# The seam between a quantised map and an attention: the first scale from row maxima, and a new order of the second pass and of the attention's start

### What is the reference?

```python
def quant_act_uint8(x):
    s = jnp.maximum(jnp.max(x), 1e-8) / 255.0          # one scale for the whole tensor
    return jnp.clip(jnp.round(x / s), 0.0, 255.0) * s, s
def quant_linear(x, w, b):                             # weights: int8 per output channel; bias rounded
    xq, s_in = quant_act_uint8(x)
    ...
# layer 1, feed-forward: h = relu(quant_linear(ln(x), w1, b1)); x = x + tanh(gate) * quant_linear(h, w2, b2)
# layer 2, attention:    x = x + tanh(gate) * (softmax(q k^T / sqrt(8)) v) @ Wo.T, q from ln(x), k and v from ctx
```

### What was edited?

The map's first scale is the maximum of the normalised x. It is now taken from the row maxima of x itself, from which each row's mean is subtracted and which are multiplied by its inverse deviation; the normalisation, transposes and copy of the last group stand inside the first pass. In the second pass the order of statistics, normalisations, queries and outputs is another; queries of groups 0 and 1, scores of batches 0 and 1 and their negated maxima stand in it, and in front of the attention's steps the shifted scores of batch 0 and the scores of batch 2. The queries of groups 2 and 3 stand two steps later than before. Clears of parts and values go from GpSimd to ScalarE in part, and the set-up of one weight of the last layer stands between the two passes.

```diff
     def front_vector(self, dve, s):
+        n = self.at(s, 4)
+        if n is not None:
+            dve.tensor_reduce(self.seen[:, GB * n:GB * n + GB], self.x[:, GB * n:GB * n + GB, :], AX.X, ALU.max).then_inc(self.seen_ready, 1)
         n = self.at(s, 5)
-        if n is not None:
-            reach(dve, self.turned, n - 1)
...
-        n = self.at(s, 6)
-        if n is not None:
-            dve.wait_ge(self.xt_ready, n + 1)
-            dve.tensor_reduce(self.seen[:, n:n + 1], self.x_t[:, GT * n:GT * n + GT], AX.X, ALU.max).then_inc(self.seen_ready, 1)
+        if n is not None and n + 1 < GROUPS:
+            self.front_rows(dve, n)
...
     def vector(self, dve):
         M, FT = self.MAGIC, self.FT
+        dve.wait_ge(self.norm.ready, GROUPS)
         dve.wait_ge(self.seen_ready, GROUPS)
+        dve.tensor_tensor(self.seen[:], self.seen[:], self.norm.mv[:, :, 0], ALU.subtract).then_inc(self.seen_ready, 1)
+        dve.wait_ge(self.seen_ready, GROUPS + 1)
+        dve.tensor_tensor(self.seen[:], self.seen[:], self.norm.rstd[:], ALU.mult).then_inc(self.seen_ready, 1)
+        dve.wait_ge(self.seen_ready, GROUPS + 2)
         dve.tensor_reduce(self.local[:, 0:1], self.seen[:], AX.X, ALU.max).then_inc(self.local_ready, 1)
...
             if n == 1:
+                self.front_rows(dve, GROUPS - 1)
...
-            if n == GROUPS - 1:
-                heads.row_maxima(dve, 0, 0)
+            if n == 5:
+                heads.queries_rest(dve, 0)
             if n > 0:
                 self.scaled_rows(dve, n - 1)
-            if n in (1, 4, 6):
-                self.stats(dve, {1: 0, 4: 1, 6: 2}[n])
             if n == 2:
+                self.stats(dve, 0)
+            if n == 3:
+                self.stats(dve, 1)
                 heads.normalise(dve, 0)
-            if n == 5:
-                heads.queries_rest(dve, 0)
+            if n == 6:
+                heads.normalise(dve, 1)
+        heads.row_maxima(dve, 0, 0)
         heads.row_maxima(dve, 0, 1)
+        heads.row_maxima(dve, 1, 0)
         self.scaled_rows(dve, GROUPS - 1)
-        heads.normalise(dve, 1)
+        heads.queries_rest(dve, 1)
+        heads.row_maxima(dve, 1, 1)
...
+    def second_tensor(self, pe):
...
-                    if n == 5:
-                        heads.turn_rows(pe, 0)
-                    if n > 1:
-                        outputs(n - 2)
+                if n > 1 and n != 6 and f == 1:
+                    outputs(n - 2)
             if n == 5:
+                heads.turn_rows(pe, 0)
+            if n == 6:
                 heads.queries(pe, 0)
-        outputs(GROUPS - 2)
+                outputs(4)
+        outputs(6)
+        heads.turn_rows(pe, 1)
         pe.wait_ge(self.u_ready, self.UNITS)
         heads.scores(pe, 0, 0)
-        outputs(GROUPS - 1)
+        heads.queries(pe, 1)
         heads.scores(pe, 0, 1)
+        outputs(7)
+        heads.scores(pe, 1, 0)
...
             @block.scalar
-                m1.scalar(act)
+                m1.first_scalar(act)
+                tail.setup_scalar_centred(act)
+                a.clear_parts_scalar(act, 1)
+                m1.second_scalar(act)
+                a.take_rows(act, 1)
+                act.wait_ge(m1.again, m1.UNITS)
+                a.clear_values_scalar(act, 1)
+                a.take_queries(act, 1)
                 act.wait_ge(m1.hq_ready, GROUPS)
-                a.clear_parts_scalar(act, 2)
                 for s in range(7, a.STEPS):
                     if s == 8:
                         act.wait_ge(m1.y_ready, GROUPS)
-                    a.scalar(act, s, 5 if s == 8 else None)
+                    a.scalar(act, s, QUERIES_AT.get(s))
+                    if 8 <= s < 12:
+                        a.clear_quarter_scalar(act, 2, s - 8)
...
             @block.tensor
-                pe.wait_ge(tail.kept, 3)
-                m1.tensor(pe)
-                for s in range(7, a.STEPS):
-                    if s == 9:
-                        pe.wait_ge(m1.y_step, GROUPS)
-                    a.tensor(pe, s, 5 if s == 8 else None)
+                m1.first_tensor(pe)
+                tail.setup_centred(pe)
+                m1.second_tensor(pe)
                 pe.wait_ge(tail.kept, 3)
+                a.turn_negatives(pe, 0)
+                a.shifted(pe, 0, 0)
+                a.scores(pe, 1, 1)
+                a.scores(pe, 2, 0)
+                a.scores(pe, 2, 1)
+                pe.wait_ge(m1.y_step, GROUPS)
+                for s in range(9, a.STEPS):
+                    a.tensor(pe, s, QUERIES_AT.get(s))
...
-STATS_AGAIN_AT = {7: 3, 8: 4, 13: 5, 15: 6, 19: 7}
-NORM_AGAIN_AT = {10: (3, 5), 18: (5, 7), 22: (7, 8)}
+QUERIES_AT = {9: 0, 11: 9, 13: 0, 15: 13}
+CUTS_AT = {10: 0, 12: 10, 14: 0, 16: 14}
+ROWS_AT = {11: 0, 12: 0, 13: 11, 14: 12}
+STATS_AGAIN_AT = {8: 2, 10: 3, 13: 4, 17: 5, 21: 6, 24: 7}
+NORM_AGAIN_AT = {9: (2, 3), 12: (3, 4), 14: (4, 5), 18: (5, 6), 22: (6, 7), 25: (7, 8)}
```

More of the change, by code:

```diff
@@ L211, in normalise @@
             last.then_inc(self.xn_ready, 1)
[L213 to L220, removed]
-        last.then_inc(self.parts_clear[i], 1)
@@ L223, in clear_parts_scalar, with clear_parts @@
[L223 to L229, removed]
+    def clear_parts(self, pool, i):
+        pool.memset(self.parts_t[i][:].bitcast(F32), 0.0).then_inc(self.parts_clear[i], 1)
@@ new lines, in clear_side, with clear_parts_scalar @@
+    def clear_side(self, pool, i, side):
+        for r in range(0, self.PAIRS, 2):
+            last = pool.memset(self.parts_t[i][:, side, r:r + 2].bitcast(F32), 0.0)
+        last.then_inc(self.parts_clear[i], 1)
+    def clear_parts_scalar(self, act, i):
+        flat = self.parts_t[i][:].rearrange("p s r t -> p (s r t)").bitcast(F32)
+        act.activation(flat, self.g["ident"][:, 0:1].to_broadcast([128, 2 * self.PAIRS * GT // 2]), ACT.Copy,
+                       scale=0.0).then_inc(self.parts_clear[i], 1)
@@ new lines, in clear_quarter_scalar, with clear_values_scalar @@
+    def clear_quarter_scalar(self, act, i, quarter):
+        r = self.PAIRS // 2 * (quarter % 2)
+        flat = self.parts_t[i][:, quarter // 2, r:r + self.PAIRS // 2].rearrange("p r t -> p (r t)").bitcast(F32)
+        act.activation(flat, self.g["ident"][:, 0:1].to_broadcast([128, self.PAIRS * GT // 4]), ACT.Copy,
+                       scale=0.0).then_inc(self.parts_clear[i], 1)
+    def clear_values_scalar(self, act, i):
+        pairs = self.v_aug[i][:].rearrange("t b (p a) e -> t (b p) (a e)", a=2)
+        ones = self.g["ones_bf"][:, 0:1].unsqueeze(2).to_broadcast([128, GB * self.PAIRS, 8])
+        zeros = self.g["ident"][:, 0:1].unsqueeze(2).to_broadcast([128, GB * self.PAIRS, 32])
+        act.activation(pairs[:, :, 16:48], zeros, ACT.Copy, scale=0.0)
+        act.activation(pairs[:, :, 8:16], ones, ACT.Copy)
+        act.activation(pairs[:, :, 56:64], ones, ACT.Copy)
@@ L231, in clear_values @@
     def clear_values(self, eng, i):
         pairs = self.v_aug[i][:].rearrange("t b (p a) e -> t (b p) (a e)", a=2)
[L233 to L239, removed]
+        eng.memset(pairs[:, :, 16:48], 0.0).then_inc(self.v_clear, 1)
         eng.memset(pairs[:, :, 8:16], 1.0).then_inc(self.v_clear, 1)
@@ L346, in scores, with shifted, turn_negatives @@
         last.then_inc(self.s_ready, 1)
+    def shifted(self, pe, n, half):
+        j4 = n % GB
+        pt, neg, pick = self.parts_t[n // GB % 3], self.negmax_t[n % 2], self.g["pick"]
+        if half == 0:
+            pe.wait_ge(self.neg_taken, n + 1)
+        reach(pe, self.probs_ready, 2 * n + half)
+        for j in range(4):
+            p = 4 * half + j
+            for a in range(2):
+                lo = 64 * a
+                pe.matmul(self.ps_e[:, a, j], pt[lo:lo + 64, 1, p, T * j4:T * j4 + T],
+                          pt[lo:lo + 64, 0, p, T * j4:T * j4 + T], start=True, stop=False)
+            for a in range(2):
+                lo = 64 * a
+                last = pe.matmul(self.ps_e[:, a, j], pick[lo:lo + 64, p], neg[lo:lo + 64], start=False, stop=True)
+        last.then_inc(self.e_ready, 1)
+    def turn_negatives(self, pe, n):
+        pe.wait_ge(self.negmax_ready, n + 1)
+        reach(pe, self.out_n_ready, n - 2)
+        reach(pe, self.neg_taken, n)
+        pe.transpose(self.ps_neg, self.negmax[n % self.BUFS][:].rearrange("t a r -> t (a r)"),
+                     self.g["ident_bf"][:]).then_inc(self.neg_turned, 1)
     def row_maxima(self, dve, n, half):
@@ L368, in sync @@
             if n < 3:
-                sp.wait_ge(self.parts_clear[n], 1)
+                sp.wait_ge(self.parts_clear[n], (2, 1, 4)[n] if self.ahead else 1)
             reach(sp, self.e_ready, 8 * (n - 2))
@@ L404, in cut_q, with negate @@
         pool.tensor_tensor(parts[:, 2], self.q_left[:], parts[:, 1], ALU.subtract).then_inc(self.q_cut, 1)
-    def gpsimd(self, pool, s):
+    def negate(self, pool, n):
+        neg, m, r = self.negmax[n % self.BUFS], self.rowmax[n % self.BUFS], self.maxrest[n % self.BUFS]
```

(190 more changed lines are left out.)

7 lines of the change are left out of this document (4 added, 3 removed).

### Where does the old version spend its time?

How to read it: one execution, slowest core, us unless ns; L and a number is a source line. 1 busy time by engine, 2 the same in 40 slices (tenths; PEclk the granted TensorE clock), 3 DMA queues, 4 the chain that set the end, 5 groups by cost and what they waited for, 6 DMA issues and landing times.

```text
span 796.4 us, 20872 instructions
## 1 busy us (share of the span) xinstructions
PE 702.0 (88%) x7961; PEld 489.4 (61%) x7966; DVE 563.3 (71%) x1431; ACT 410.4 (52%) x748; POOL 409.0 (51%) x918
## 2 busy tenths in 40 slices
PE   6689999998999999999799787758999998598884
PEld 2366667775666666666578653535666766477663
DVE  4788777866677766666358778777888885557663
ACT  5366777664222222222276368746677676355551
POOL 6977555753003201011356477488466655478863
PEclk9799999999999999999999987869999999889997
DMA  5855333104443234433012034205323310001101
GB/s 149 217 160 191 110 105 86 45 3 108 109 107 86 50 81 109 107 71 64 14 41 67 1 99 152 72 24 147 96 82 100 101 32 2 15 14 54 54 18 37
DMA packets 64323, 63.27 MB, mean 79 GB/s; under 512 B 4625, under 2 KB 54497, under 8 KB 63969
## 3 DMA queue, kind: packets, MB, share of 16 engines
q1 hardware_dynamic: 63504, 57.99, 28.0%
q10 hardware_dynamic: 720, 3.95, 1.4%
HBM read 37.55 MB, written 5.51 MB: 54 GB/s over the span
## 4 chain that ended last, share of the span: by engine, by line
PE 25%; DVE 13%; POOL 7%; ACT 3%; issue 2%; DMA 0%; DVEq 0%; POOLq 0%; ACTq 0%
PE later_ps L548 3%; DVE n_stats L72 2%; DVE m_seen_h L1244 2%; PE later_ps L534 2%; DVE a_rowmax L352 2%; PE later_ps L344 2%; POOL n_rough L90 2%; PE later_ps L538 1%; PE later_ps L609 1%; POOL x L1845 1%; PE later_ps L318 1%; PE later_ps L572 1%; PE later_ps L2071 1%; PE later_ps L1999 1%; DVE x L1888 1%
## 5 line engine op out<-in xcount | busy, mean ns | idle before, releaser
L88 POOL TENSOR_SCALAR n_eps_var<-n_mv 128x4 f32<-128x4 f32 (+1 forms) x31 | 11.0, 355 | 198.1 <-DVE n_mv L79 183.8
L775 ACT ACTIVATE m_silu<-ps_s 128x512 f32<-128x512 f32 x64 | 38.2, 597 | 115.8 <-PE ps_e L813 114.3
L352 DVE TENSOR_REDUCE a_rowmax<-ps_s 128x8 f32<-128x1024 f32 x64 | 78.1, 1220 | 17.2 <-PE ps_s L344 16.1
L352 DVE TENSOR_REDUCE a_rowmax<-later_ps 128x8 f32<-128x1024 f32 x64 | 78.0, 1219 | 16.8 <-PE later_ps L344 15.9
L473 ACT ACTIVATE a_probs<-later_ps 128x1024 f32<-128x1024 f32 x64 | 65.7, 1026 | 28.1 <-PE later_ps L538 26.0
L736 DVE TENSOR_TENSOR m_prod<-m_silu,ps_e 128x512 f32<-128x512 f32 x64 | 43.8, 684 | 50.9 <-ACT m_silu L775 50.9
L473 ACT ACTIVATE a_probs<-ps_e 128x1024 f32<-128x1024 f32 x64 | 65.6, 1025 | 26.4 <-PE ps_e L538 23.0
L812 PE MATMUL ps_s<-m_xs,wp 128*128 128x512 f32 x128 | 66.3, 599 | 0.0
L813 PE MATMUL ps_e<-m_xs,wp 128*128 128x512 f32 x128 | 65.4, 592 | 0.0
L741 DVE TENSOR_TENSOR m_hid<-m_prod,a_parts_t 128x512 f32<-128x512 f32 x64 | 44.3, 692 | 7.0
L414 POOL TENSOR_TENSOR a_negmax<-a_zeros,a_rowmax 128x16 bf16<-128x16 f32 x64 | 14.3, 223 | 63.7 <-DVE a_rowmax L352 63.6
(11 more groups left out here) (406 smaller groups left out, 1933.1 us busy)
## 6 DMA issues: line engine op xcount, KB each, us to landing
a_parts_t<-a_q_parts SPq DMA_DIRECT2D x96, 128.0 KB, 2.6
a_parts_t<-combine SPq DMA_DIRECT2D x16, 768.0 KB, 10.1
a_parts_t<-a_k_parts SPq DMA_DIRECT2D x48, 128.0 KB, 2.7
a_parts_t<-key_parts SPq DMA_DIRECT2D x48, 128.0 KB, 3.0
a_ctx_b<-ctx_t SPq DMA_DIRECT2D x16, 256.0 KB, 3.7
a_parts_t<-combine SPq DMA_DIRECT2D x16, 256.0 KB, 4.0
a_cs<-ctx_t SPq DMA_DIRECT2D x16, 256.0 KB, 2.7
key_parts<-a_k_parts SPq DMA_DIRECT2D x6, 384.0 KB, 2.7
```

Of the source, the lines that this page charges most:

```text
L352: dve.tensor_reduce(self.rowmax[n % self.BUFS][:, :, 4 * half:4 * half + 4], self.ps_s, AX.X, ALU.max).then_inc(self.max_ready, 1)
```

### How fast was the old version?

| what | value |
|---|---|
| time, median of 3 runs | 798.52 us |
| the profiled execution's own time | 798.32 us |
| its span | 796.4 us |
| busy: TensorE / VectorE / ScalarE / GpSimd | 88% / 71% / 52% / 51% |
| granted TensorE clock, mean of the span | 0.955 |
| TensorE busy and granted clock, 480 to 500 us | 14.89 of 20 us, 0.74 |
| TensorE busy and granted clock, 520 to 540 us | 11.76 of 20 us, 0.66 |
| TensorE busy and granted clock, 610 to 620 us | 10.00 of 10 us, 1.00 |

### What was expected?

Between about 440 and 565 us no engine is full and chains crossing engines set the end, with steady attention behind. Terms 2 - 0.5 + 2 + 5.5 = 9 us gained gave 789.5 us, range 782 to 796.5.

### Did it help?

New time over old: 1.0046, so close to no change.

The changed kernel takes 804.03 us (median of 11 executions, 799.77 to 805.59) where the kernel before takes 799.63 us (11 executions, 798.31 to 801.65): a ratio of 1.0046, 95% interval 1.0030 to 1.0062. It is slightly slower; 789.5 us and a gain of 9 us had been forecast. Executions of one kernel differ in their mean granted TensorE clock, in the changed kernel from 0.945 to 0.958, and the traced one is its fastest: a span of 797.8 us against 796.4. The opening of the program, which the change doesn't touch, is 2.3 us later in this trace (the first update of x by the first attention stands at 69.31 us against 67.03), more than the whole difference of the spans.

The account below looks back on a forecast made before the run.

Parts of the forecast that it names:

- The first scale: Map's first scale: three small VectorE operations after the inverse replace normalising, transposes, copy and reduction; 3.2 us gained.
- The last normalisation: Moves into the first pass, where VectorE is the limit: costs 1.1 us, leaving about 2 us of the 3.2.
- The clear of 3.63 us: ScalarE clear, now behind one more copy and the tail's set-up: may cost 0.5 us.
- The second pass: Map's second pass: statistics two groups ahead of their use end VectorE's 1.77 us wait for the inverse; 2 us gained.
- The start of the attention: Attention's fill to first group's output: early scores, shifted scores, group 1 queries, and clears leaving GpSimd gain 5.5 us.
- The strongest way to the other side: Second-pass stalls from early queries and clears lose 3 us, delayed attention steps 8: about 801 us; chance of slower 0.07.

### Why was the prediction wrong?

**The main cause.** The change cuts the zeroing of the third parts buffer (it holds the split queries and keys of the attention's third group of four batches) into four pieces of 1.05 us on ScalarE, one in each of four steps of the attention; before, it was one ScalarE instruction of 3.62 us at the end of the map's second pass. SyncE may start the transfers of the third group's keys only behind the last piece, and the queries' stand behind those in the same queue. In the first trace of the changed kernel the last piece ends at 549.00 us, twelve transfers go out from 549.02, most of them some 0.6 us behind the one before, and the landing lets TensorE go on at 559.82, after 3.25 us idle. With the four pieces moved ahead of and into the first step, and nothing else changed, the kernel took 793.6 and 791.5 us, ratios of 0.9910 and 0.9906 to the kernel before, where the change as made has 1.0046 and 1.0011. With the pieces early and the transfers alone made late again it took 800.4 us. So one late clear turned a gain of 7 to 8 us into none.

The Trainium skill's "DMA: Bandwidth & Descriptors" (Anatomy of one DMA — SWDGE (gpsimd) path) says that any wait for a semaphore is done by the issuing sequencer before dispatch, not by the DMA engines. The trace agrees, for transfers that SyncE issues: the keys' start 0.02 us behind the last piece, and the queries' stand in line behind the keys'.

**Where the time goes in the traced executions.** The second trace of the changed kernel and the trace with the pieces early part by 6.8 us. 1.8 us are lost before the third group, where the pieces stand ahead of the copies of outputs on ScalarE, for which TensorE waited 1.7 us in two waits against 0.5 with the pieces early. 3.6 us are lost at the wait, which is 3.83 us long in this trace. 1.4 us are lost behind it: from 557 to 566 us the granted clock is 0.81 of 2.4 GHz, with the first matmuls behind the wait at the lower of the two levels, 1.2 GHz; without the wait it is 1.00 there. The stretch at the lower level differs between traces, and with it the loss. Here are one stretch of the changed kernel and one of the kernel with the pieces early and the transfers held back (stretch, length; busy time of PE, PEld, DVE, ACT, POOL; granted clock; DMA share, GB/s):

```profile
560.00:563.00 3.00, 3.00 (x41) 2.06 (x43) 1.68 (x3) 0.60 (x1) 1.12 (x5) 0.50 0.69 209
```

```profile
556.00:565.00 9.00, 7.62 (x79) 5.29 (x81) 4.07 (x8) 1.78 (x3) 4.33 (x14) 0.50 0.36 103
```

In the changed kernel TensorE worked at half clock for some 3 us behind a wait of 3.83 us; with the transfers held back it worked at half clock for 7.6 us behind a wait of 4.33 us, and 3.4 us were lost behind the wait. The Trainium skill's "TensorE: Matmul & The Clock Gate" (HAM oscillation — how this bites in real kernels) tells of a kernel whose matmuls start at the low clock after each wait for a transfer; both stretches agree with that.

**The terms of the sum.** The kernel before and the changed kernel, each in its second trace, and the kernel with the pieces early; their openings are alike (the first update of x by the first attention stands at 69.18, 69.40 and 69.38 us). A row maximum is the maximum of one half of a batch's scores, so the 16th is the last of the second group of four batches:

| start of, us | before | changed | pieces early |
|---|---|---|---|
| inverse of the first scale | 465.44 | 459.94 | 459.85 |
| inverse of the second scale | 493.68 | 490.30 | 490.24 |
| first activation of the second pass | 494.38 | 491.59 | 491.50 |
| last scaled rows of the map | 528.83 | 527.77 | 527.76 |
| 16th row maximum | 561.06 | 554.63 | 552.85 |
| 18th row maximum | 566.38 | 563.64 | 556.87 |
| first update of x by the attention | 567.78 | 565.04 | 558.27 |
| fourth update of x | 620.15 | 619.65 | 612.87 |
| span | 798.3 | 797.9 | 791.2 |

- *The first scale was to gain 3.2 us.* It came 5.5 us earlier: right in kind, and too small. From the last update of x ahead of it to the inverse of the scale it is 6.56 us after 9.68, so the 3.1 us that were forecast are there. The other 2.4 us lie ahead of that update, which starts at 453.38 us after 455.76. In the kernel before, a maximum over a transposed group stood in front of it on VectorE and waited 2.52 us for the copy of that group:

```profile
455.15 0.69 DVE L1189 TENSOR_REDUCE m_seen<-a_parts_t 128x1 f32<-128x512 f32 x1 [2.52 <-ACT a_parts_t L1204]
```

  The maxima of x itself wait for no copy. The prediction took the end of this chain alone and left that wait out.
- *The last normalisation was to cost 1.1 us in the first pass.* From the first scale to the second it is 30.36 us after 28.24, so 2.1 us for the whole stretch: mis-sized by 1.0, if all of it is the normalisation's, which no run separates.
- *The clear of 3.63 us behind one copy and the tail's set-up was to cost 0.5 us.* From the second scale to the first activation it is 1.29 us after 0.70: 0.6, right, as the activation now follows the end of the clear.
- *The second pass was to gain 2 us, as VectorE no longer waits for the inverse.* The wait fell from 1.77 to 0.57 us, but from the first activation to the last scaled rows the pass became 1.7 us longer (36.18 after 34.45). The change puts a second normalisation into it, of 3.28 us in the first trace, and with it queries and row maxima of the attention; on TensorE the second group's queries now stand ahead of the map's last outputs, and the chain of waits goes from that normalisation over those queries (521.02 us) to the last outputs (524.17) and their scaling (527.29). This step was wrong: it counted the wait that goes and not the work that comes in. Part of what the pass loses so, the attention's start gains.
- *The start of the attention was to gain 5.5 us, from early scores and queries and from clears that leave GpSimd.* From the last scaled rows to the 16th row maximum it is 26.86 us after 32.23, so 5.4 us, right. There the changed kernel was 6.4 us ahead. (One reading behind this term was off: from the second turning of negated maxima to the bias of the first group's output it is 27.7 us, not 28.5, as 28.5 counts from the turning's weight load.) This is the term in which the prediction failed all the same, as it was to hold up to the first group's output, and from the last scaled rows to the first update of x only 1.7 us of it are left (37.27 us after 38.95): it took the clears as work that leaves an engine, and did not ask when the last of them ends and which transfers wait for that. By the fourth update of x the lead was 0.5 us.
- *The strongest way to the other side was named as early queries that stall VectorE, clears that stall ScalarE within the pass, and slower steps from extra statistics.* It was another: a clear that holds a queue of transfers. The slower steps exist too: from the first to the fourth update of x it is 54.61 us after 52.37, so 2.2 us, and just as much with the pieces early. 1.7 of them lie between the first and the second update (19.30 us after 17.59). There TensorE makes the queries of two groups in place of one's, 3.5 us of matmuls in place of 1.7: queries that stand two steps later have moved behind the first update.

With the pieces early the sum nearly holds: the lead is 7.1 us in the span of these traces, against the 9 forecast, and both medians lie inside the forecast's range. That is luck in part: the first scale gained 2.3 us more than its term, the second pass lost 1.7 us where it was to gain 2, the attention's start up to the first update of x gained 8.4 us in place of 5.5, and the slower steps took 2.2.

**What stays open.** The traced executions explain a change of nearly nothing (797.9 against 798.3 us). That the medians were 4.4 us slower on the first occasion and 0.3 on the second comes with executions at a lower mean clock: 12 of 21 of the changed kernel stand above 801.5 us at 0.952 or less (one more, at 801.9 us, has 0.957). None of the nine executions with the pieces early is of that sort, but no trace of the changed kernel itself caught one, and where they lose their time is not shown.

### What carries over to other kernels?

A clear, a copy or any small job that releases a transfer has a date: the transfer's issue time, times their number in the queue, plus the landing, counted back from the first use (here 10.8 us, from 549.00 to 559.82). Before such a job is spread over steps to make it cheap for its engine, work out when its last piece ends, since the wait for all pieces is a wait for the last one. When a change that pulls work forward gains nothing, compare the two traces event by event (here by the row maxima): the place where a lead of 6.4 us drops to 2.7 within two maxima names the cause.

### What did the runs show of the hardware?

A TensorE that idled 3.8 us between two stretches of almost unbroken work went on at half clock for some 3 us, and 1.4 us were lost behind the 3.6 of the wait itself. With the pieces early and the transfers held back, where it idled 4.3 us, the clock stood at 0.50 from 556 to 565 us, with 7.6 us of work in that stretch, and the loss behind the wait was 3.4 us (7.5 less 4.1). So one wait for a transfer cost 5.0 us in one trace and 7.5 in the other. Twelve transfers of 128 KB issued by SyncE one behind the other held its queue for 8.5 us (549.02 to 557.54), and the last landed 2.2 us later (559.77). The same program's opening differs by over 2 us between executions (its first update of x at 67.03 and 69.18 us in the same kernel), which is more than the difference first looked for between the two traces.
